# Narrower selection products, halved first loads, a moved rank step and sixteen spare products in an attention and FFN kernel

## The diff under test

The selection product streams 32 columns, and VectorE repeats them as it masks. Loads 0 and 1 are issued as two halves each, and the waits for them follow. The conversions of the first tokens and of the first weights alternate. The dummies around `mix` are three and two, not two and three. `down_ranks` comes behind the second half of chunk 9. `down_lora` does part of its products before `td_lo` is ready. Sixteen spare products of several forms stand at the end of TensorE's stream; nothing reads them.

```diff
-WARM, REWARM = 7, (2, 3)
+WARM, REWARM = 7, (3, 2)
...
-    steps += [("L", f), ("D", f - 1, 0), ("A",), ("D", f - 1, 1)] + down(f)
+    steps += [("L", f)] + down(f - 1) + [("A",)] + down(f)
...
+                if n < 2:
+                    sp.dma_start(raw[:, n, 0:UNIT], weights[n][:, 0:UNIT]).then_inc(ld_half[n], 16)
+                    sp.dma_start(raw[:, n, UNIT:2 * UNIT], weights[n][:, UNIT:2 * UNIT]).then_inc(ld_raw[n], 16)
...
-                        mm = pe.matmul(bank_sel[t][:, 0:P], onehot[:, k, col(t)],
-                                       table[:, k, :].unsqueeze(1).to_broadcast([P, BPT, SEQ]),
+                        mm = pe.matmul(bank_sel[t][:, 0:SEQ], onehot[:, k, col(t)], table[:, k, :],
...
                         pe.matmul(dst[t][:, :], t_hi[:, k, col(t)], ring(0)[0][:, col(k, BANK)], start=k == 0, stop=False)
-                    for t in range(TILES):
                         pe.wait_ge(t_lo_done, t + 1)
                         pe.matmul(dst[t][:, :], t_lo[:, k, col(t)], ring(0)[0][:, col(k, BANK)], start=False, stop=False)
...
             def down_lora():
+                pe.wait_ge(td_hi_done, 1)
+                for n in range(2):
+                    pe.matmul(bank_y[n][:, 0:TOK], bd_hi[:, col(n)], td_hi[:, :], start=False, stop=False)
+                    pe.matmul(bank_y[n][:, 0:TOK], bd_lo[:, col(n)], td_hi[:, :], start=False, stop=False)
                 pe.wait_ge(td_lo_done, 1)
-                for n in range(KH):
+                for n in range(2):
+                    pe.matmul(bank_y[n][:, 0:TOK], bd_hi[:, col(n)], td_lo[:, :], start=False, stop=True
+                              ).then_inc(y_done, 1)
+                for n in range(2, KH):
...
+            def spare():
+                row, left = w_hi[:, 0, 0:2 * TOK], sgn[:, 0, 0:P]
+                forms = [(left, row[:, 0:TOK], TOK)] * 3
+                forms += [(left, row.rearrange("p (n a) -> p a n", a=2)[:, 0], TOK)] * 3
+                forms += [(left, row[:, 0:HALF].unsqueeze(2).to_broadcast([P, HALF, 4]), TOK)] * 3
+                forms += [(left, row[:, 0:HALF], HALF)] * 4 + [(left, row[:, 0:P], P)] * 3
+                for stationary, moving, n in forms:
+                    pe.matmul(bank_s[:, 0:n], stationary, moving, start=True, stop=True)
...
+            spare()
...
-                act.wait_ge(ld_raw[load % RAWS], 16 * (load // RAWS + 1))
+                if load < 2 and UNITS[u][1] == 0:
+                    act.wait_ge(ld_half[load], 16)
+                else:
+                    act.wait_ge(ld_raw[load % RAWS], 16 * (load // RAWS + 1))
...
-            act.wait_ge(ld_raw[0], 16)
-            for k in range(2):
-                act.activation(ring(0)[0][:, col(k, HID)], raw[:, 0, col(k, HID)], ACT.Copy).then_inc(first_hi, 1)
+                if t == 0:
+                    act.wait_ge(ld_half[0], 16)
+                act.activation(ring(0)[0][:, col(t, HID)], raw[:, 0, col(t, HID)], ACT.Copy).then_inc(first_hi, 1)
...
-                                  bank_sel[t][:, 0:P].rearrange("p (b n) -> p b n", n=SEQ),
+                                  bank_sel[t][:, 0:SEQ].unsqueeze(1).to_broadcast(shape),
```

More of the change, by code:

```diff
@@ L240, in build @@
         ld_raw = [sem(f"ld_raw{n}") for n in range(RAWS)]
+        ld_half = [sem(f"ld_half{n}") for n in range(2)]
         ld_mask = [sem(f"ld_mask{n}") for n in range(2)]
@@ L341, in load_weights @@
                     sp.wait_ge(lo_done, LOAD_END[n - RAWS] - 1)
-                if n < ATT_LOADS:
+                if n < 2:
+                    sp.dma_start(raw[:, n, 0:UNIT], weights[n][:, 0:UNIT]).then_inc(ld_half[n], 16)
+                    sp.dma_start(raw[:, n, UNIT:2 * UNIT], weights[n][:, UNIT:2 * UNIT]).then_inc(ld_raw[n], 16)
+                elif n < ATT_LOADS:
                     sp.dma_start(raw[:, n % RAWS, :], weights[n]).then_inc(ld_raw[n % RAWS], 16)
```

## What the kernel has to compute

```python
c = einsum('bct,bcd->bdt', x, cond_w[itok_a])        # a 32x32 mix chosen per batch
qkv = silu(c @ qkv_w.T)                              # 32 heads of 128, decayed linear attention
xf = attn(q, k, v);  xf = xf * rsqrt(mean(xf * xf) + eps)
x = x + (sigmoid(c @ gate_w.T) * (norm_w * xf)) @ out_w.T
g, u = lora(x, W_gate, A_gate, B_gate), lora(x, W_up, A_up, B_up)   # rank 16, chosen per batch
y = lora(silu(g) * u, W_down, A_down, B_down)        # 1376 inner features, 11 chunks of 128
x = x + y @ (mean|W| * sign(W)).T + bias
```

## The kernel as it stood

| | |
|---|---|
| median of 3 runs | 318.36 us (317.47 to 318.81) |
| span of the profiled execution, slowest core | 316.5 us |
| spans of the eight cores | 314.4 to 316.5 us |
| TensorE busy | 309.1 us (98%) |
| VectorE, ScalarE busy | 181.6 us, 183.2 us |
| share of TensorE in the chain that ended last | 94% |
| DMA share of 16 engines' span by the weight queue | 50.4% |

### Its profile

How to read it: one execution, slowest core, us unless ns; L and a number is a source line. 1 busy time by engine, 2 the same in 40 slices (tenths; PEclk the granted TensorE clock), 3 DMA queues, 4 the chain that set the end, 5 groups by cost and what they waited for, 6 DMA issues and landing times.

```text
span 316.5 us, 8898 instructions; the slowest of 8 cores (314.4 to 316.5 us)
## 1 busy us (share of the span) xinstructions
PE 309.1 (98%) x3468; PEld 295.6 (93%) x3468; DVE 181.6 (57%) x251; ACT 183.2 (58%) x280; POOL 31.1 (10%) x32
## 2 busy tenths in 40 slices
PE   8899999999999999999999999999999999999996
PEld 7799899989998999999899989998998889999986
DVE  2656656954557445745474555557455776456524
ACT  1657578555637853766377556637666436665411
POOL 0001010058103000300300030003003000000000
PEclk9999999999999999999999999999999999999999
DMA  6998997557783757475625738662832005554001
GB/s 145 319 331 300 285 310 258 210 192 183 257 288 115 215 202 253 157 274 157 245 98 185 263 139 289 229 200 104 248 118 104 1 15 184 169 158 179 1 2 66
DMA packets 10648, 58.94 MB, mean 186 GB/s; under 512 B 1520, under 2 KB 3184, under 8 KB 5104
## 3 DMA queue, kind: packets, MB, share of 16 engines
q1 hardware_dynamic: 9504, 53.08, 50.4%
q0 software_dynamic: 816, 5.05, 5.2%
q10 hardware_dynamic: 288, 0.26, 0.2%
HBM read 57.86 MB, written 0.52 MB: 184 GB/s over the span
## 4 chain that ended last, share of the span: by engine, by line
PE 94%; DVE 3%; issue 2%; ACT 1%; DVEq 0%; POOL 0%; ACTq 0%; POOLq 0%
PE bank L331 28%; PE bank L333 27%; PE bank L332 27%; PE bank L508 3%; PE bank L492 2%; PE bank L651 1%; PE bank L410 1%; PE bank L567 1%; PE bank L421 1%; PE bank L637 1%; PE bank L451 1%; DVE rstd L959 1%; DVE x L1024 1%; DVE x L969 0%; DVE w_lo L860 0%
## 5 line engine op out<-in xcount | busy, mean ns | idle before, releaser
L856 DVE TENSOR_TENSOR w_lo<-side_raw,w_hi 128x1024 fp32r<-128x1024 f32 (+1 forms) x85 | 95.8, 1152 | 39.8 <-ACT w_hi L718 39.6
L333 PE MATMUL bank<-t_hi,w_lo 128*128 128x256 f32 x384 | 106.1, 276 | 0.2 <-issue 0.2
L331 PE MATMUL bank<-t_hi,w_hi 128*128 128x256 f32 x384 | 106.2, 276 | 0.0
L332 PE MATMUL bank<-t_lo,w_hi 128*128 128x256 f32 x384 | 106.0, 276 | 0.0
L718 ACT ACTIVATE w_hi<-side_raw 128x1024 fp32r<-128x1024 f32 (+1 forms) x85 | 82.3, 996 | 3.4 <-DMA side_raw<-ffn_w_dram 2.3
L333 PEld LDWEIGHTS bank<-t_hi,w_lo 128*128 128x128 f32 x384 | 72.1, 188 | 0.4 <-issue 0.4
L331 PEld LDWEIGHTS bank<-t_hi,w_hi 128*128 128x128 f32 x384 | 72.1, 188 | 0.3
L332 PEld LDWEIGHTS bank<-t_lo,w_hi 128*128 128x128 f32 x384 | 72.1, 188 | 0.3
L331 PE MATMUL bank<-go_hi,w_hi 128*128 128x256 f32 x128 | 36.4, 284 | 0.1
L860 DVE SCALAR_TENSOR_TENSOR w_lo<-side_raw,norm_sb,w_hi 128x512 fp32r<-128x512 f32 x32 | 22.6, 749 | 23.9 <-ACT w_hi L724 21.1
L333 PE MATMUL bank<-go_hi,w_lo 128*128 128x256 f32 x128 | 35.5, 278 | 0.8 <-issue 0.8
(11 more groups left out here) (137 smaller groups left out, 480.4 us busy)
## 6 DMA issues: line engine op xcount, KB each, us to landing
side_raw<-weights_dram SPq DMA_DIRECT2D x40, 1024.0 KB, 6.1
side_raw<-ffn_w_dram SPq DMA_DIRECT2D x11, 768.0 KB, 4.2
mask_sb<-masks_dram SPq DMA_DIRECT2D x8, 128.0 KB, 9.3
side_raw<-lin_n_dram POOLq DMA_DIRECT2D x1, 1024.0 KB, 6.2
side_raw<-lin_t_dram POOLq DMA_DIRECT2D x1, 1024.0 KB, 6.2
side_raw<-x_tok_dram SPq DMA_DIRECT2D x1, 512.0 KB, 5.4
xt<-x_t_dram SPq DMA_DIRECT2D x1, 512.0 KB, 5.0
out_dram<-x SPq DMA_DIRECT2D x2, 128.0 KB, 1.7
```

Source lines behind the costliest of these rows:

```text
L331: pe.matmul(dst, l_h, r_h, start=first, stop=False, skip_group_check=shared)
L332: pe.matmul(dst, l_h, r_l, start=False, stop=False, skip_group_check=shared)
L333: return pe.matmul(dst, l_l, r_h, start=False, stop=last, skip_group_check=shared)
L856: dve.tensor_tensor(lo, src, hi.bitcast(F32), ALU.subtract).then_inc(lo_done, 1)
```

## Timing with the edit

The kernel needs nearly the same time, 0.31% more.

The changed kernel took 319.73 us (median of 15), the kernel before 318.54 us (median of 15 beside it). The ratio is 1.0031, 95% interval 1.0018 to 1.0044: slower by 1.0 us (0.0031 x 318.54), where 316.4 us had been forecast. A few disturbed executions, in which some cores ran at a lower granted clock throughout, are left out of this and every other ratio, though not out of the medians.

A forecast was written before the change was run, and what follows sets the result against it. TensorE, busy for 98% of the span, was taken as the bound, so only the two ends could give: 1.0 + 0.4 + 0.6 = 2.0 us off 318.36, so 316.4 us, 8 times in 10 within 315.0 to 318.4.

The forecast's parts named there:

- Step 1: At the start: the selection product with a quarter of the columns takes 1.5 to 2 us instead of 3.14.
- Step 2: At the start, behind the selection: the clock stays as it was and the mix keeps its 2.02 us; counted as nothing.
- the prediction's rival: At the start: narrow selection keeps the clock low, mix and first projection at half pace, 320.4 us; slower by over 0.5%: 0.06.
- Step 3: At the start: the mix starts near 7.4, 1.0 us earlier; alternating conversions bring the first projection product forward, 0.4 us.
- Step 4: At the end: the other half chunk fills the rank products' 0.63 us wait for the last activation, gaining 0.6 us.
- Step 5: At the end: the sixteen spare products take an estimated 2 us, end before the last stores, and cost nothing.

## Afterwards

### Why the prediction was wrong

The main cause: the selection with 32 columns is not shorter, and with it TensorE's clock is still low, or low again, when the mix runs. With this one edit alone the kernel before took 1.0059 (1.0031 to 1.0088) of its time, +1.9 us; with only this edit undone the changed kernel took 0.9989 (0.9964 to 1.0013) of the time before, against 1.0031 with it, so its loss was gone.

**Step 1, a selection of a quarter of the columns takes 1.5 to 2 us instead of 3.14: wrong.** On the slowest core it took 3.53 us, where nothing of the 1.1 to 1.6 us forecast was saved. Its instructions by tile, slowest core of the changed kernel (durations in ns, min/median/max):

```profile
L414 PEld LDWEIGHTS bank<-head,side_raw x16: 288/333/333, 4.4 to 7.6; 128*128 128x128 f32 x16
L414 PE MATMUL bank<-head,side_raw x16: 327/401/401, 4.5 to 7.7; 128*128 128x32 f32 x16
```

The same of the kernel before:

```profile
L410 PEld LDWEIGHTS bank<-head,side_raw x16: 188/333/337, 4.7 to 7.5; 128*128 128x128 f32 x16
L410 PE MATMUL bank<-head,side_raw x16: 271/421/554, 4.7 to 7.6; 128*128 128x128 f32 x16
```

The median weight load is 333 ns at either width, and a product of 32 columns lasts 401 ns against 421. The pace does not change with the width: one instruction each 0.21 us, (3.53 - 0.40) / 15, and the slow mix of 128 columns below the same, (3.60 - 0.42) / 15. Nor does it at the high clock: on cores where it had risen before the selection, the narrow one took 1.94 or 1.95 us, and selections of 128 columns in other runs took as little as 1.97 to 2.05. The 1.94 lies in the forecast range, but by the clock and not by the width. What both widths share is the 128x128 weight load, so it is the likely limit; no run changed it. The prediction had named this ("the stationary tiles stay 128 wide") and then counted half of the gain all the same. The Trainium skill, "TensorE: Matmul & The Clock Gate", section "LDWEIGHTS (loading the stationary operand)", says that a load's time goes by the columns of the stationary operand. By that rule fewer moving columns leave the loads as long as they were, and the trace agrees: 333 ns at both widths.

**Step 2, a term put at nothing, the clock stays as it was and the mix keeps its 2.02 us: wrong.** That the mix would run at half pace was the prediction's rival, and it came true. The mix is the same work in both kernels. Slowest core of each, weight loads and products of the mix by tile, after and then before:

```profile
L424 PEld LDWEIGHTS bank<-side_raw x16: 333/333/333, 9.1 to 12.3; 128*128 128x128 f32 x16
L424 PE MATMUL bank<-side_raw x16: 404/421/421, 9.3 to 12.5; 128*128 128x128 f32 x16
```

```profile
L421 PEld LDWEIGHTS bank<-side_raw x16: 186/192/192, 8.4 to 10.1; 128*128 128x128 f32 x16
L421 PE MATMUL bank<-side_raw x16: 275/275/348, 8.4 to 10.2; 128*128 128x128 f32 x16
```

333 against 192 ns for the same load: by these durations the lower of the two levels (1.2 GHz) in the first, the higher (2.4 GHz) in the second. In 24 core records with 32 columns the mix was slow in 16; with 64 columns in 2 of 8, and only partly; with 128 columns in none of 32. Before the mix TensorE did the same in all of them but for the width of the selection and one dummy, and the changed kernel with that dummy put back kept a slow mix on five of eight cores. The Trainium skill, "TensorE: Matmul & The Clock Gate", section "What's actually happening", says that the clock follows how busy TensorE has been lately. The profile counts TensorE as busy for 0.90 to 1.00 of every microsecond from 1.5 to 10.5 us on the slowest core of either kernel, so here its busy share does not tell the two heads apart, and this trace can neither bear out the rule nor refute it.

**The rival's size was too large.** The prediction gave it 320.4 us, and a chance of 0.06 to anything slower by over 0.5%. On the slowest core the mix began 0.87 us later, mostly through the three dummies at the low clock (1.63 us against 0.61 for two), and lost 1.58 us (3.60 - 2.02). The gap from its end to the first projection product then shrank by 1.27 us (1.47 to 0.20), and from there to the last value products it took 0.80 us longer (13.09 to 18.54 us, before 11.91 to 16.56), part of it a wait of 0.32 us for the low part of the second token tile. That makes 1.98 us. The clock had risen just ahead of the first projection, so "the following products with it" did not happen in this execution: the first weight part's products stand at the same pace as before. 2.4 us at the head, less 0.5 at the end, is 1.9 us on the median core; the timed ratio, over more executions, gives 1.0 us.

**Step 3, a mix that starts 1.0 us earlier, and 0.4 us from the alternating conversions: the first did not come, the second only where the first weights had arrived.** Core 4 of the changed kernel was the one whose clock had risen: selection 1.94 us, mix at 7.20 us, earlier than the 7.4 forecast. Its timeline:

```profile
7.20 1.98 PE L424 MATMUL bank<-side_raw 128*128 128x128 f32 x16
...
9.87 0.63 ACT L814 ACTIVATE w_hi<-side_raw 128x512 fp32r<-128x512 f32 x1 [0.89 <-DMA side_raw<-weights_dram]
...
10.75 0.47 PE L442 MATMUL bank<-w_hi,t_hi 128*128 128x512 f32 x1 [1.13 <-ACT w_hi L814]
```

ScalarE then waited 0.89 us for the first weights. The last value products of that core began at 15.91 us, and at 15.94 on the same core before: nothing came of it. With 128 columns in the changed kernel the median was 16.56 us against 16.12, and five cores waited for that load. On core 0 of that kernel the weights were there in time:

```profile
8.21 2.02 PE L425 MATMUL bank<-side_raw 128*128 128x128 f32 x16
...
10.80 0.47 PE L443 MATMUL bank<-w_hi,t_hi 128*128 128x512 f32 x1
...
15.98 1.07 PE L459 MATMUL bank<-w_lo,t_hi 128*128 128x512 f32 x4
```

From the mix to the last value products that is 7.77 us, against 8.14 on the same core of the kernel before (from 7.77 to 15.91 us). The first product follows the mix 0.9 us sooner, and its successors, which wait for the second token tile, take 0.5 us of it back: the 0.4 us that were forecast. The prediction looked at what released the mix and did not ask when the first weights arrive. Halving the loads was not tried by itself. Where ScalarE waited for them, it began at 9.5 to 11.2 us with halved loads (15 cores) and at 10.3 to 12.2 with whole ones (13 cores), so no sign is left that halving made the first weights later.

**Step 4, 0.6 us at the end, from the half chunk that fills the wait ahead of the rank products: right in mechanism, 0.5 us in size.** The 0.63 us wait ahead of the rank products is gone in every trace with the new order, and the stretch behind fell from 8.52 to 8.02 us. In the time the gain could not be seen: with the end alone changed the ratio was 1.0013 (0.9987 to 1.0039), and in that trace the last stores landed 1.7 to 1.9 us late on four cores, for a reason that stays open.

**Step 5, the spare products cost nothing: right.** Added alone they gave a ratio of 0.9997 (0.9984 to 1.0010). In the changed kernel they end at 317.70 us, and the span at 318.3.

### What to carry to other kernels

Before counting a gain from fewer streamed columns, look at the weight load's duration beside the product's: here, with a 128-column stationary tile and a load of 333 ns beside a product of 421, a quarter of the columns saved nothing. In the first microseconds streaming that looks like waste may go with an earlier rise of the clock; compare one fixed product's duration (here the mix, 421 or 275 ns) on all cores before and after. And for any step made earlier at the start, find what the next step waits for, since the metric is the slowest of eight cores and one late load or late clock sets it.

### What the runs showed of the hardware

At the start the recorded clock did not show the low level. Granted clock by stretch (us, TensorE busy, instructions, clock, DMA share, GB/s), the slowest core after and then before:

```profile
9.50:10.50 1.00, 1.00 (x6) 1.00 0.99 401
```

```profile
9.50:10.50 1.00, 1.00 (x11) 1.00 0.96 287
```

Both say busy 1.00 and clock 1.00, with 6 and 11 instructions of the same mix. So until the first rise the level has to be read from durations. A fall after that rise was recorded: with the narrow selection alone, one core had 0.65 and then 0.50 granted from 7.5 us on, while its mix took 3.35 us. The Trainium skill, "TensorE: Matmul & The Clock Gate", section "Seeing it yourself", warns that recorded clock events are unreliable; for the start this trace agrees, by a factor of 1.7 (333 against 192 ns).

The cores of one execution do not share the moment of the rise: in the changed kernel one core was at the high clock from 4.67 us on and the other seven were still low at 9.2 us, and their spans differ by up to 4.4 us (313.9 and 318.3).

The clock can fall again within the first projection. Twice, with 64 and with 128 columns, TensorE had waited 1.38 and 2.00 us for the first rounded weights; it then had 0.50 granted over 2 and 3 us, and from the first projection product to the ninth it took 3.4 and 3.3 us, where other cores of these two kernels took 2.4 and 1.9.
